# Fixed places for the attention scores, an earlier W2 load, and two sets of sums moved from VectorE to GpSimd

**Profile.** How to read it: one execution, slowest core, us unless ns; L and a number is a source line. 1 busy time by engine, 2 the same in 40 slices (tenths; PEclk the granted TensorE clock), 3 DMA queues, 4 the chain that set the end, 5 groups by cost and what they waited for, 6 DMA issues and landing times.

```text
span 3120.2 us, 40443 instructions; the slowest of 8 cores (3101.3 to 3120.2 us)
## 1 busy us (share of the span) xinstructions
PE 3048.6 (98%) x14680; PEld 1357.6 (44%) x14976; DVE 1400.7 (45%) x2177; ACT 774.4 (25%) x979; POOL 125.5 (4%) x241
## 2 busy tenths in 40 slices
PE   7998999999999999999999999999999999999999
PEld 3453334444444444444444444444444444444444
DVE  1445665555555555576777777773111200111110
ACT  1353442333333333243343434330000000000000
POOL 3100000000000000000000000000000000000000
PEclk9999999999999999999999999999999999999999
DMA  9992468878787878478777777667999999886761
GB/s 173 203 216 61 168 215 174 169 169 163 169 167 164 174 161 176 110 191 182 204 190 202 192 200 198 190 172 228 300 286 298 288 318 276 265 263 222 257 228 68
DMA packets 320031, 628.18 MB, mean 201 GB/s; under 512 B 73824, under 2 KB 244832, under 8 KB 292576
## 3 DMA queue, kind: packets, MB, share of 16 engines
q1 hardware_dynamic: 183312, 344.02, 35.4%
q0 software_dynamic: 34128, 143.15, 28.7%
q10 hardware_dynamic: 102400, 138.42, 12.9%
HBM read 532.73 MB, written 204.47 MB: 236 GB/s over the span
## 4 chain that ended last, share of the span: by engine, by line
PE 92%; DMA 3%; issue 2%; DVE 2%; POOL 1%; ACT 1%; ACTq 0%; DVEq 0%; POOLq 0%; SPq 0%
PE ps L1244 48%; PE ps L1271 31%; PE ps L1063 6%; PE ps L1135 5%; PE ps L1193 2%; DMA t1b<-s_t 1%; DMA w2b<-w 1%; DVE xq L584 1%; DMA bs<-s_wb 0%; PE ps L1083 0%; PE ps L1167 0%; DMA wvb<-wvb_ 0%; DVE negm L706 0%; POOL wob L439 0%; POOL wvab L450 0%
## 5 line engine op out<-in xcount | busy, mean ns | idle before, releaser
L1244 PE MATMUL ps<-xq,wset 128*128 128x512 bf16 x5000 | 1145.3, 379 | 9.2 <-issue 2.2
L1271 PE MATMUL ps<-db,da 128*128 128x512 bf16 x4390 | 962.4, 379 | 4.7
L1244 PEld LDWEIGHTS ps<-xq,wset 128*128 128x128 bf16 x5120 | 493.9, 98 | 620.9 <-issue 37.9
L1271 PEld LDWEIGHTS ps<-db,da 128*128 128x128 bf16 x4480 | 438.4, 98 | 528.6
L834 DVE TENSOR_TENSOR acc<-acc,ps 128x1024 f32<-128x1024 f32 x96 | 113.4, 1218 | 851.5 <-PE ps L1271 792.5
L1244 PE MATMUL ps<-xq,raw 128*128 128x512 bf16 x2007 | 481.2, 380 | 7.7 <-ACT sil L974 4.0
L1244 PEld LDWEIGHTS ps<-xq,raw 128*128 128x128 bf16 x2048 | 197.3, 98 | 255.3 <-issue 25.1
L1135 PE MATMUL ps<-bs,xq 128*128 128x512 bf16 x877 | 200.3, 386 | 20.8 <-ACT rbuf L945 10.0
L1063 PE MATMUL ps<-wob,wvb 128*128 128x512 bf16 x873 | 196.3, 381 | 4.4 <-DMA wvb<-wvb_ 3.2
L1001 ACT ACTIVATE wst<-ps 128x1024 bf16<-128x1024 f32 x128 | 131.7, 1029 | 129.7 <-PE ps L1193 119.5
L985 ACT ACTIVATE t1ev<-ps 128x1024 bf16<-128x1024 f32 x128 | 123.9, 1022 | 146.5 <-PE ps L1193 146.5
(11 more groups left out here) (96 smaller groups left out, 1682.7 us busy)
## 6 DMA issues: line engine op xcount, KB each, us to landing
db<-s_ws SPq DMA_DIRECT2D x70, 2048.0 KB, 12.1
raw<-w POOLq DMA_DIRECT2D x64, 1024.0 KB, 11.2
s_hs<-hid SPq DMA_DIRECT2D x64, 896.0 KB, 6.8
s_ws<-wsb ACTq DMA_DIRECT2D x64, 896.0 KB, 5.6
da<-s_hs SPq DMA_DIRECT2D x56, 1024.0 KB, 14.9
w2b<-w POOLq DMA_DIRECT2D x64, 512.0 KB, 15.3
s_t<-t1ev ACTq DMA_DIRECT2D x64, 512.0 KB, 9.0
t1b<-s_t SPq DMA_DIRECT2D x128, 256.0 KB, 5.8
```

The lines of the kernel that those rows point to most:

```text
L1244: mm = eng.matmul(bank(ubank(u, pos)), lhs[:, c * 1024 + d * 128:c * 1024 + (d + 1) * 128], xq[:, XBLK[i] * 8192 + d * 1024 + q * 512:XBLK ...
L1271: mm = eng.matmul(ps[:, PAIR[tt] * 1024 + c * 512:PAIR[tt] * 1024 + (c + 1) * 512], da[slot][:, kk * 512 + tt * 128:kk * 512 + (tt + 1) * ...
```

**Starting point.**

- time, median of 3 runs: 3112.07 us (lowest 3111.47)
- the profiled execution, its own time: 3121.78 us
- span in its profile, slowest core: 3120.2 us (the eight: 3101.3 to 3120.2)
- TensorE busy over the span: 3048.6 us, 98%
- VectorE busy / ScalarE busy: 1400.7 us, 45% / 774.4 us, 25%
- GpSimd busy: 125.5 us, 4%, all of it issuing transfers
- TensorE busy from 255 to 540 us: 259.57 of 285.00 us
- products of the second stage (L1135): first start 274.6, last start 502.9 us

**Computes.**

```python
# x: (8, 2048, 2048); Wq, Wk: (64, 2048); Wv, Wo: (2048, 2048)
# W1, W3: (8192, 2048); W2: (2048, 8192); float32
xn = layernorm(x)                                  # last axis
# attention: all 16 heads share one score matrix, so A is common to them
A = softmax((xn @ Wq.T) @ (xn @ Wk.T).T)           # (2048, 2048) per batch element
att = (A @ (xn @ Wv.T)) @ Wo.T                     # = A @ (xn @ (Wo @ Wv).T)
# feed forward
hidden = silu(xn @ W1.T) * (xn @ W3.T)
hidden = fwht(hidden) / sqrt(8192)                 # Walsh-Hadamard along 8192
x = x + att + hidden @ W2.T
```

**Change tried.** Four things are done. The score tiles stand at fixed places: one at place 1 of each group 1 to 11, a second one at place 4 of the odd groups from 3; on ScalarE the two copies of a group come ahead of any softmax work, and the first group has none. W2's first two tiles are asked for ahead of the third and fourth piece of W1/W3, in the one queue of GpSimd. The row sums of the attention (`a_sums`, five per pair of tiles) are done by GpSimd instead of VectorE. The last two sums of x (blocks 6 and 2, the second in place) are done by GpSimd, in four pieces of 256 columns, each awaited by the two groups that read it, instead of all at once by VectorE.

```diff
-SCORE = [49 * i // 8 for i in range(16)]
+SCORE_AT = [(g, pos) for g in range(1, 12) for pos in ((1, 4) if g % 2 and g > 1 else (1,))]
 # GpSimd
+            def x_sums_low(c):
+                xcol = xq[:].rearrange("p (i d t) -> p i d t", i=7, d=8)
+                t = slice(c * 256, (c + 1) * 256)
+                if c == 0:
+                    evicted(eng, ("qk", 1))
+                    eng.wait_ge(wb_out[0], 16 * 4)
+                    eng.wait_ge(wb_out[1], 16 * 3)
+                eng.tensor_tensor(out=xcol[:, 6, :, t], in0=xcol[:, 2, :, t], in1=xcol[:, 3, :, t],
+                                  op=ALU.add).then_inc(xl_done, 1)
+                eng.wait_ge(xl_done, 1 + 2 * c)
+                eng.tensor_tensor(out=xcol[:, 2, :, t], in0=xcol[:, 2, :, t], in1=xcol[:, 0, :, t],
+                                  op=ALU.subtract).then_inc(xl_done, 1)
+
+            def a_sums(j):        # word for word as on VectorE
...
+            for c in range(4):
+                x_sums_low(c)
+            for j in range(8):
+                a_sums(j)
-            for n in range(4):
+            for n in range(2):
                 load_raw(n)
-            n1 = 0
+            for n in range(2):
+                load_w2(n)
+            for n in range(2, 4):
+                load_raw(n)
+            n1 = 2
 # VectorE
-            x_sums(6)
-            x_sums(2)
             wb_sums(7)
...
+                    if pos == 1 and (g - 1, 4) in SCORE_AT:
+                        softmax_end(SCORE_AT.index((g - 1, 4)))
+                    if pos == 4 and (g, 1) in SCORE_AT:
+                        softmax_end(SCORE_AT.index((g, 1)))
+                    if (g, pos) in SCORE_AT:
+                        row_max(SCORE_AT.index((g, pos)))
+                    u_combine(g, pos)
 # ScalarE: both copies first, then
+                if (g - 1, 4) in SCORE_AT:
+                    scale_rows(SCORE_AT.index((g - 1, 4)))
+                if (g, 1) in SCORE_AT:
+                    exponent(SCORE_AT.index((g, 1)))
+                if g >= 1:
+                    store_u(g - 1)
+                for i in range(TT):
+                    if i % 2 == 1 and SCORE_AT[i] in ((g - 2, 4), (g - 1, 1)):
+                        store_a(i // 2)
+                if (g, 4) in SCORE_AT:
+                    scale_rows(SCORE_AT.index((g, 1)))
+                    exponent(SCORE_AT.index((g, 4)))
...                                # copy of product 4 into usb, as before
+                if (g, 1) in SCORE_AT and (g, 4) not in SCORE_AT:
+                    scale_rows(SCORE_AT.index((g, 1)))
 # TensorE, u_product
-                    if pos == 3:
-                        eng.wait_ge(xs_done, 20)
+                if hf == 0 and i % 2 == 0 and pos == 3:
+                    eng.wait_ge(xl_done, 2 + i)
```

More of the change, by code:

```diff
@@ L166, in build_program @@
     u_out = [sem("u_out0"), sem("u_out1")]
-    xs_done = sem("xs_done")
+    xs_done, xl_done = sem("xs_done"), sem("xl_done")
     raw_in = [sem(f"raw_in{i}") for i in range(4)]
@@ L458, in _ @@
                     eng.dma_start(out=wqkb[:], in_=wqk).then_inc(wqk_in, 16)
+            def x_sums_low(c):
[11 more added lines that the diff above has]
+            def a_sums(j):
+                v, o = blocks(abuf, 1024)[:, 4 * (j % 2):4 * (j % 2) + 4, :], blocks(asb, 1024)
+                eng.wait_ge(a_done, 2 * j + 2)
+                if j >= 1:
+                    eng.wait_ge(a_out[(j - 1) % 2], 32 * ((j - 1) // 2 + 1))
+                eng.tensor_tensor(out=o[:, 0, :], in0=v[:, 2, :], in1=v[:, 3, :], op=ALU.add).then_inc(as_done, 1)
+                eng.tensor_tensor(out=o[:, 1, :], in0=v[:, 0, :], in1=v[:, 3, :], op=ALU.add).then_inc(as_done, 1)
+                eng.tensor_tensor(out=o[:, 2, :], in0=v[:, 0, :], in1=v[:, 1, :], op=ALU.add).then_inc(as_done, 1)
+                eng.wait_ge(as_done, 5 * j + 3)
+                eng.tensor_tensor(out=v[:, 1, :], in0=v[:, 3, :], in1=v[:, 1, :], op=ALU.subtract).then_inc(as_done, 1)
+                eng.tensor_tensor(out=v[:, 2, :], in0=v[:, 2, :], in1=v[:, 0, :], op=ALU.subtract).then_inc(as_done, 1)
+            for c in range(4):
+                x_sums_low(c)
+            for j in range(8):
+                a_sums(j)
             def load_raw(n):
@@ L478, in load_w2 @@
                 eng.dma_start(out=cols(w2b, n % 4, 2048), in_=w2[n]).then_inc(w2_in[n % 4], 16)
-            for n in range(4):
+            for n in range(2):
                 load_raw(n)
-            n1 = 0
+            for n in range(2):
[3 more added lines that the diff above has]
+            n1 = 2
             for u in range(NU):
                 for f in folds(u + 2):
-                    if f < NB:
+                    if f < NB and f >= n1:
                         load_w2(n1)
@@ L572, in x_sums @@
                     evicted(eng, ("qk", 1))
-                if blk == 6:
-                    eng.wait_ge(wb_out[0], 16 * 4)
-                    eng.wait_ge(wb_out[1], 16 * 3)
                 if blk == 1:
@@ L578, in x_sums @@
                     eng.wait_ge(xs_done, 4)
[L579 to L582, removed]
+                p0, p1, op = {5: (0, 1, ALU.add), 1: (1, 3, ALU.subtract), 4: (0, 3, ALU.add)}[blk]
                 for d in range(0, 8, 2):
@@ L635, in softmax_end @@
                 eng.reciprocal(out=arcp[:, e:e + 1], in_=atot[:, e:e + 1]).then_inc(recip_done, 1)
[L638 to L648, removed]
             def u_sums(g):
@@ L697, in w_sums, with row_max @@
                                       op=ALU.subtract).then_inc(wsum, 1)
[L699 to L713, removed]
+            def row_max(i):
+                eng.wait_ge(sc_full, 4 * i + 4)
+                if i >= 2:
+                    eng.wait_ge(sc_exp, 2 * i - 2)
+                eng.reduce_max(out=negm[:, i % 2:i % 2 + 1], in_=ps[:, 2048:4096], axis=AXX,
+                               negate=True).then_inc(negm_done, 1)
+            for g in range(NG):
+                for pos in range(7):
+                    if pos == 1 and (g - 1, 4) in SCORE_AT:
[5 more added lines that the diff above has]
+                    u_combine(g, pos)
+                if g == NG - 1:
                     w_sums(0, 0)
                     w_sums(0, 1)
-                if pos == 6:
-                    u_sums(g)
+                u_sums(g)
             w_sums(0, 2)
@@ L931, in scale_rows @@
                 eng.activation(out=rows, in_=rows, func=AF.Copy, scale=arcp[:, i % 2:i % 2 + 1]).then_inc(a_done, 1)
[L933 to L949, removed]
-                    store_u(g - 1)
[L951 to L957, removed]
@@ new lines, in _ @@
+            for g in range(NG):
+                eng.wait_ge(u_full, uf(g, 0))
+                if g >= 1:
+                    eng.wait_ge(ucomb, ustep(g - 1, "c22"))
+                eng.activation(out=cols(rbuf, 0, 512), in_=bank(xbank(g, 0)), func=AF.Copy).then_inc(ucopy, 1)
+                eng.wait_ge(u_full, uf(g, 1))
+                eng.activation(out=cols(rbuf, 1, 512), in_=bank(xbank(g, 1)), func=AF.Copy).then_inc(ucopy, 1)
+                if (g - 1, 4) in SCORE_AT:
+                    scale_rows(SCORE_AT.index((g - 1, 4)))
+                if (g, 1) in SCORE_AT:
+                    exponent(SCORE_AT.index((g, 1)))
+                if g >= 1:
+                    store_u(g - 1)
+                for i in range(TT):
[4 more added lines that the diff above has]
+                    exponent(SCORE_AT.index((g, 4)))
+                eng.wait_ge(ucomb, ustep(g, "w"))
+                if g >= 1:
+                    eng.wait_ge(us_done, 4 * g)
+                else:
+                    eng.wait_ge(wb_out[1], 16 * 5)
+                eng.activation(out=blocks(usb)[:, 15, :], in_=bank(xbank(g, 4)), func=AF.Copy).then_inc(uc21, 1)
+                if (g, 1) in SCORE_AT and (g, 4) not in SCORE_AT:
+                    scale_rows(SCORE_AT.index((g, 1)))
@@ L1169, in _ @@
                         mm.then_inc(s1_full, 1)
[L1170 to L1173, removed]
+            for g in range(NG):
+                for pos in range(7):
+                    if (g, pos) in SCORE_AT:
+                        do_score(SCORE_AT.index((g, pos)))
+                    u_product(g, pos)
             def do_fold(f):
```

**Predicted.** TensorE, busy 98% of the span, was taken to bound the kernel. Waits and clock returning 18 us, less 6 us for GpSimd holding ScalarE's queue, left 12 us gained: 3100 us, range 3084 to 3138.

**After the run.** The kernel now needs 1.8% more time.

The changed kernel takes 1.0185 times the time before (95% interval 1.0161 to 1.021), about 3170 us, 58 us more; its profiled execution took 3165.0 us. Disturbed executions are left out of every ratio here. The range given ended at 3138 us: the time came out above it. That the kernel is slower is clear; whether by over 2% is not, as the interval holds 1.02.

A forecast was written before the change was run, and what follows sets the result against it.

The forecast's parts named there:

- TensorE bounds the stage, and little can be won: From 255 to 540 us TensorE is busy 259.57 of 285 us; at most 25 us and lost clock can return.
- 18 us come back from waits for copies, W2 and a combination: TensorE's waits: 10.0 us for ScalarE's first copy, 3.7 for W2, 2.4 for a combination, plus 2 of clock.
- GpSimd takes two to four times as long, and costs 6 us in all: GpSimd's sums against VectorE's 1.2 and 0.69 us; ScalarE's queue standing at a pair's store costs 6 us.
- The first pieces of x leave TensorE's wait as it is: First two pieces of x end at 277 to 282 us; the present wait ends at 282, its 2.2 us stay.
- The strongest way to slower: VectorE's sums stand behind GpSimd's 2.7 us sums; twelve groups 4 us late, 48 less 18 gained: 3142 us, one in four.

**Why the prediction was wrong.**

**The main cause.** The time came out 1.85% longer mainly because VectorE's ordinary sums, those with two operands in SBUF, stood behind GpSimd's sums one for one while GpSimd was doing arithmetic. A VectorE sum of 0.42 us took 2.34 us beside GpSimd's row sums of 2.12 us and 4.27 us beside its sums of x of 4.05 us. VectorE's row maxima, exponentials on ScalarE, score tiles and combinations then came late in turn. For the row sums this is shown by replacing GpSimd's row sums with fills that keep it busy almost as long (10.05 us for the first pair against 11.41) but read nothing: VectorE's sums went back to 0.69 and 0.42 us, and the ratio to the time before fell from 1.0185 (1.0161 to 1.021) to 1.006 (1.0039 to 1.008). With the row sums back on VectorE altogether it was 1.005. The stage where the change acts, from first to last product, took 226.7 us before and 278.9 us after the change, 249.2 with the fills and 242.3 with the row sums on VectorE (means of eight cores): of the row sums' 36.6 us, 29.7 go with the reading and some 7 with GpSimd's length. The "SBUF — State Buffer" page of the Trainium skill, section "Who interferes with whom", says that an instruction of VectorE with two SBUF inputs and one of GpSimd that reads SBUF exclude each other for the whole instruction, and that one which only writes does not; these traces agree: a 0.42 us sum took 2.34 us beside GpSimd's sums and 0.42 beside its fills.

**Point by point.**

- *TensorE bounds the stage, and little can be won.* Right: no variant of the change that was run came out faster than the kernel before, and what was lost was lost in TensorE's time: on one core the stage took 227.7 us before and 277.7 after, and the whole span of that core grew by 50.3 us.
- *18 us come back from waits for copies, W2 and a combination.* Wrong. With all sums back on VectorE and only the fixed places and W2's order kept, the waits for the first copy and for W2 did go and that for the combination fell from 2.4 to 1.0 us, but the ratio was 1.0014 (0.9999 to 1.0029). TensorE's waits on one core were 20.4 us there against 22.6: score tiles now waited 12.3 us for exponentials, most of it behind stores: 7.9 us where the exponentials had first to wait for a store to land before they might write over its rows, 4.16 where the issue of a store held ScalarE's queue. The step that failed was to count removed waits as won without following the exponentials to the store.
- *GpSimd takes two to four times as long, and costs 6 us in all.* The duration was right: 2.12 us against 0.69 for a row sum and 4.05 against 1.2 for a sum of x, a factor of about three. The "GPSIMD Engine Reference" of the Trainium skill, section "Performance versus the Vector engine", has 4497 ns for 2048 fp32 elements; the trace has 4052 ns for 2048 bf16. The cost was not: 1.0185 - 1.0014 = 1.7%, about 53 us. This is the larger mistake, and the step that put the time outside the range. The 6 us priced GpSimd's own length, with ScalarE's queue standing at a pair's store until GpSimd is done. That did happen, and its size was about right: TensorE lost 3.62 and 6.50 us behind two such stands on one core, and the fills put it at some 7 us. What the sum had at nothing is what GpSimd's reading does to VectorE, which for the row sums alone comes to 29.7 us of the stage.
- *The first pieces of x leave TensorE's wait as it is.* The wait for them was 1.8 us, as forecast, but behind it stood a gap of 12.2 us that was not: VectorE's last sums of the W blocks, four of which took 4.26 to 4.27 us each beside GpSimd, held up a store and through it the combination. Starting most of GpSimd's pieces of the sums of x after those sums cut this gap to 0.70 us, and the next VectorE sums beside GpSimd then made one of 7.30 us.
- *The strongest way to slower: each VectorE sum stands behind one of GpSimd's, 48 us lost.* This is what happened, and it had a chance of one in four, at 3142 us; the range, which ended at 3138, left it out. That its 48 us came near the 53 lost is in part luck: it had twelve groups late by 4 us, where on one core six groups were late by 3.3 to 6.7 us from the row sums, and it had neither the sums of x nor the lower clock behind the gaps. And no 18 us came back to set against it.

How the loss of 1.0185 divides: with the row sums alone put back on VectorE 1.005 was left, with the sums of x alone put back 1.0138. So the row sums are about 1.3 of the 1.85 points and the sums of x about 0.4. Of the growth of 50.0 us on one core, TensorE's named waits on the stage's products and score tiles account for 54.1 - 17.3 = 36.8 us. Another 12.2 us are longer matmuls: the same 896 products and 64 score matmuls were busy for 225.6 us against 213.4. The granted clock was 0.77 to 0.94 in the slices that hold such waits, where before it was 0.94 to 1.00 in all but the first (0.80), that is, matmuls ran at the lower of the two levels (1.2 GHz) for a part of them: four matmuls behind a gap took 1.04 us instead of 0.61.

What stays open: whether the reading also explains all of the 0.4 points of the sums of x. The run that started most of them later (1.0039, 1.0024 to 1.0053, against 1.005 without) moved the gap, and no run kept GpSimd as long busy there without reading.

**What to carry to other kernels.**

Before moving elementwise work to an idle GpSimd, list what VectorE does in the same stretch: here every VectorE sum with two SBUF operands that met GpSimd's sums took about the length of one of them as its own, while those that read PSUM for one operand were left alone, and fills on GpSimd, which read nothing, hurt none. Short VectorE sums beside long GpSimd sums lost most, and starting GpSimd's later only changed, in the one run that did so, which sums were hit. And when a wait is taken away, follow the waiting work to its own next limit (here the store that frees its buffer) before counting the time as won.

**What the runs showed of the hardware that had not been expected.**

GpSimd and VectorE alternated strictly: with both queues full, four VectorE sums took 1.88, 2.34, 2.34 and 2.33 us, one GpSimd sum each, and GpSimd's own sums grew only from 2.12 to at most 2.57 us. The short instructions pay for the long ones. VectorE's combinations, with one operand in PSUM, kept their 0.68 us beside GpSimd's sums (start 295.00 us in the changed kernel, where GpSimd was in a sum of x from 294.93 to 298.98), and a GpSimd fill of 1024 bf16 elements per partition took 0.95 us, less than half of a sum of that size.
